# First attention: the features made by ScalarE and GpSimd instead of VectorE, and the rounding of the last layer's weights moved into the second attention

### What does this kernel compute?

```python
def _phi(x):                      # = max(x, 0) + exp(min(x, 0))
    return jax.nn.elu(x) + 1.0
x = layernorm(X); q, k, v = _phi(qkv[0]), _phi(qkv[1]), qkv[2]
S_t = S_{t-1} + k_t v_t^T ;  z_t = z_{t-1} + k_t          # along the sequence
out_t = (S_t^T q_t) / max(z_t . q_t, 1e-6) ;  X = X + out @ w_out
...
# last layer: three products with weights w_in, w1 (hidden) and w2 (experts)
```

### What does the change do?

Features: ACT now also makes relu(x) from PSUM into a new buffer `pos` (the old place of `qk`), and POOL adds `pos` and `ex` into `qk`, which has three places of its own. VectorE's stage is gone. PE's next q, k, v waits for ACT's three reads of bank 7 and not for the features. Rounding: `cut_high` and `cut_low` leave the pipeline of the first attention and run at the end of every third step of the second one (steps 4, 7, ..., 49) on the same two engines; PE waits for them before the last layer's first product.

```diff
-        qk = early[:, 3 * KV:3 * KV + C * 2 * D].rearrange("p (c a) -> p c a", c=C)
+        qk = sb("qk", [128, 3, 2 * D])
+        pos = early[:, 3 * KV:3 * KV + C * 2 * D].rearrange("p (c a) -> p c a", c=C)
...
+            def features(k, c, b):                                     # POOL
+                pool.wait_ge(s["s1_pos"], k + 1)
+                pool.wait_ge(s["s1_exp"], k + 1)
+                if k >= 3:
+                    pool.wait_ge(s["s1_mul"], k - 2)
+                    pool.wait_ge(s["s1_kv"], k - 2)
+                pool.tensor_tensor(qk[:, k % 3, :], pos[:, c, :], ex[:, c, :], ALU.add).then_inc(s["s1_phi"], 1)
...
-            chunks(pool, ((2, key_values), (7, root1), (2, cut_low), (2, last_root), (2, fold_out)))
+            chunks(pool, ((2, features), (2, key_values), (7, root1), (2, last_root), (2, fold_out)))
...
+            def last_weights(i):                                       # POOL; ACT alike, with cut_high
+                k = (i - 4) // 3
+                if i % 3 == 1 and 0 <= k < NT:
+                    cut_low(k, k % C, k // C)
+            a_steps(pool, (causal_zeros, choose, low_parts, root3, add_constants, last_weights), first=0)
...
                 if from_(k, 2):                                        # ACT, exponentials
                     act.wait_ge(s["s1_phi"], k - 1)
+                act.activation(pos[:, c, :], PS[:, 7, 0:2 * D], ACT.Relu).then_inc(s["s1_pos"], 1)
                 act.wait_ge(s["s1_rel"], k + 1)
                 act.activation(ex[:, c, :], neg[:], ACT.Exp, scale=-1.0).then_inc(s["s1_exp"], 1)
...
-            def features(k, c, b):                                     # DVE
-                if from_(k, 2):
-                    v.wait_ge(s["s1_kv"], k - 1)
-                    v.wait_ge(s["s1_mul"], k - 1)
-                v.wait_ge(s["s1_exp"], k + 1)
-                v.scalar_tensor_tensor(out=qk[:, c, :], in0=PS[:, 7, 0:2 * D], scalar=0.0,
-                                       in1=ex[:, c, :], op0=ALU.max, op1=ALU.add).then_inc(s["s1_phi"], 1)
...
                 if k >= 1:                                             # PE, project1
-                    pe.wait_ge(s["s1_phi"], k)
+                    pe.wait_ge(s["s1_rel"], k)
+                    pe.wait_ge(s["s1_vs"], k)
+                    pe.wait_ge(s["s1_pos"], k)
...
-            pe.wait_ge(s["w_split"], NT)                               # ahead of the first layer's experts
...
                 if i == NK - 1:                                        # PE, last step of the second attention
+                    pe.wait_ge(s["w_hi"], NT)
+                    pe.wait_ge(s["w_split"], NT)
                     hidden(0, (0, 1))
```

### What does the profiler show before the change?

One profiled execution on the slowest core, in us unless ns is written; L12 is line 12 of the kernel. 1 busy time (PEld: TensorE's weight loads), 2 busy tenths in 40 slices (PEclk: granted clock), 3 DMA queues, 4 the chain that ended last, 5 costly groups with the idle time before them and its releaser, 6 DMA issues.

```text
span 522.1 us, 9852 instructions
## 1 busy us (share of the span) xinstructions
PE 499.1 (96%) x3279; PEld 430.7 (82%) x3279; DVE 387.1 (74%) x1068; ACT 275.7 (53%) x700; POOL 199.2 (38%) x320
## 2 busy tenths in 40 slices
PE   8899999888999999999999999999999998999995
PEld 6455558676998998998998998999999987889784
DVE  5899996973776776776766766766778866689784
ACT  3345543875666666675675675665666563112110
POOL 5768884551222322322322322322311211446554
PEclk9999998999999999999999999999999999999999
DMA  6500000000000000000000000000000000000000
GB/s 178 198 23 23 24 16 1 1 1 1 1 1 1 2 1 1 3 1 1 2 2 0 1 2 2 0 3 1 2 1 0 3 1 1 0 22 11 10 21 20
DMA packets 7200, 7.62 MB, mean 15 GB/s; under 512 B 1904, under 2 KB 6320, under 8 KB 7152
## 3 DMA queue, kind: packets, MB, share of 16 engines
q1 hardware_dynamic: 7152, 7.01, 4.5%
HBM read 5.96 MB, written 1.05 MB: 13 GB/s over the span
## 4 chain that ended last, share of the span: by engine, by line
PE 77%; DVE 9%; POOL 4%; issue 3%; SPq 2%; ACT 2%; DMA 1%; POOLq 0%; DVEq 0%; ACTq 0%
PE PS L1583 16%; PE PS L282 13%; PE PS L284 13%; PE PS L283 13%; PE PS L1539 5%; PE PS L1541 3%; PE PS L1301 2%; PE PS L1552 2%; DVE mid L845 2%; PE PS L1330 1%; PE PS L1300 1%; POOL early L358 1%; DMA wstage<-in_wcut 1%; PE PS L1483 1%; SPq L302 1%
## 5 line engine op out<-in xcount | busy, mean ns | idle before, releaser
L455 POOL TENSOR_SCALAR_AFFINE_SELECT pT<-pT 128x256 f32<-128x256 f32 x128 | 49.2, 409 | 195.4 <-ACT pT L674 195.4
L686 ACT CAST q_hi<-PS 1x128 fp32r<-1x128 f32 x256 | 66.2, 259 | 90.7 <-PE PS L1552 88.3
L1583 PE MATMUL PS<-U,pT 128*128 128x129 f32 x768 | 96.3, 275 | 0.2 <-DVE X L1056 0.2
L1583 PEld LDWEIGHTS PS<-U,pT 128*128 128x128 f32 x768 | 91.5, 193 | 0.4 <-issue 0.4
L1056 DVE SCALAR_TENSOR_TENSOR X<-PS,rden,X 128x128 f32<-128x128 f32 x256 | 78.1, 347 | 4.5
L1028 DVE TENSOR_TENSOR q_lo<-PS,q_hi 128x512 fp32r<-128x512 f32 x64 | 44.3, 691 | 34.7 <-ACT q_hi L665 34.6
L1039 DVE TENSOR_REDUCE negm<-PS 128x2 f32<-128x512 f32 x64 | 44.3, 693 | 31.8 <-PE PS L1541 31.5
L674 ACT ACTIVATE pT<-PS 128x768 f32<-128x768 f32 x64 | 51.9, 812 | 20.5 <-PE PS L284 20.2
L1539 PE MATMUL PS<-x_hi,q_hi 128*128 128x256 f32 (+1 forms) x256 | 47.7, 297 | 0.0
L282 PE MATMUL PS<-q_lo,x_hi 128*128 128x512 f32 (+1 forms) x128 | 43.9, 343 | 0.5 <-ACT q_hi L686 0.5
L283 PE MATMUL PS<-q_hi,x_lo 128*128 128x512 f32 (+1 forms) x128 | 43.2, 337 | 0.0
(11 more groups left out here) (247 smaller groups left out, 1196.4 us busy)
## 6 DMA issues: line engine op xcount, KB each, us to landing
U<-in_wraw SPq DMA_DIRECT2D x4, 512.0 KB, 5.6
wstage<-in_wcut SPq DMA_DIRECT2D x16, 96.0 KB, 2.0
out<-X SPq DMA_DIRECT2D x7, 128.0 KB, 1.9
X<-in_x SPq DMA_DIRECT2D x1, 640.0 KB, 5.7
X<-in_x SPq DMA_DIRECT2D x1, 256.0 KB, 3.6
expand<-in_c_expand SPq DMA_DIRECT2D x1, 256.0 KB, 3.6
wqkv<-in_wqkv SPq DMA_DIRECT2D x1, 192.0 KB, 2.4
X<-in_x SPq DMA_DIRECT2D x1, 128.0 KB, 2.5
```

The source lines that it names most:

```text
L455: last = pool.affine_select(out=blk, in_=blk, compare_op=ALU.is_ge, fill=0.0, base=0, pattern=[[0, 2], [1, 128]], channel_multiplier=-1)
L686: last = act.copy(q_hi[0:1, k % RING, h, 128 * c:128 * c + 128], PS[row:row + 1, 1, 0:128])
L1583: last = pe.matmul(Y[:, h, c, :], pT[:, k % 2, o:o + 128], u129[:, p // 2 % RING, kt, 2 * (p % 2) + h, :], start=(kt == 0), stop=(kt == c))
```

### How long did it take before?

| what | value |
|---|---|
| median of 3 runs (lowest to highest) | 523.61 us (522.89 to 523.66) |
| profiled execution: its own time, its span | 523.84 us, 522.1 us |
| busy over the span: PE, DVE, ACT, POOL | 96%, 74%, 53%, 38% |
| granted TensorE clock, mean | 0.992 of full speed |
| `cut_low` on POOL (L366), one of 16 | 594 ns |
| feature addition on DVE (L839), one of 16 | 415 ns |
| relu on ACT (L529), one of 16 | 385 ns |
| longest wait of ACT for a staged weight (L541, at 21.35 us) | 1.86 us |

### What happened to the run time?

The kernel now needs 1.1% more time.

The changed kernel takes 529.03 us (median; 528.52 to 530.33) against 523.63 us before: a ratio of 1.0109, 95% interval 1.0095 to 1.0122. The forecast was 519.9 us with a range up to 522.8 us. The profiled execution took 530.33 us, the slowest of the four, and spans 528.6 us.

What follows compares the result with a forecast made beforehand. DVE and PE together bound the first attention, PE alone the second. From 523.6 us, 3 for the pace and 1.5 for the rounding came off and 0.8 was added: about 519.9 us, range 517.3 to 522.8 us.

Steps and rivals of the forecast that it cites:

- no longer waits for a busy DVE: First attention: POOL (GpSimd) no longer waits for DVE (VectorE) before multiplying keys and values; a gain without its own size.
- The step from VectorE's relief to the pace: First attention: DVE needs 8.13 us for two chunks, not 8.79; the period falls 0.3 to 0.5 us and is then PE's.
- the expected 2 to 3.5 us: First attention: gain from the period falling 0.3 to 0.5 us, over about seven pairs of chunks.
- 1.5 us of gain in the first attention: Moved rounding: some 1 us back at the start, about 0.5 us at the end, behind POOL's subtractions.
- 0.8 us of loss in the second: Second attention: 16 casts ahead of ACT's query copy may stall PE 0.1 to 0.2 us each, 0.5 to 1.5 in all.
- the 1 us booked for the start: Start of first attention: ACT stood 1.9 us for a staged weight, ahead of copies PE needs; some 1 us returns.
- The rival named in the prediction: Second attention: each cast delays query copy to scores fully, 5.4 us; first attention gains only 2 us; 527 us; slower 0.08.
- The trade of a 0.59 us subtraction for an addition: First attention, POOL: the rounding's 0.59 us subtraction leaves, an addition the size of the 0.615 us one comes.

### Why was the prediction wrong?

The forecast was 519.9 us and faster; measured were 529.03 us for 523.63.

**The main cause: a short VectorE instruction that GpSimd's long one holds.** In the first attention VectorE bounds each denominator from below with an operation of a tensor and a constant (the guard, 128 x 16 numbers, SBUF to SBUF). When it starts while GpSimd runs its key-value multiplication (2.19 us) it ends only with that, 0.02 to 0.03 us behind it: 2.0 to 2.14 us in six of 16 chunks and 1.26 us in one more, where a free guard takes 0.16. Two chunks thereby took 9.61 us for 8.79, with VectorE busy for 9.47 of them. With the guard made as a reduction over pairs of a sum and the constant, and nothing else changed but the place of the sums, every guard took 0.17 to 0.18 us, VectorE was busy 7.78 of 8.78 us, and the changed kernel took 521.50 us: 7.5 us less. The same form in the kernel before brought 0.16% (522.94 us), so what the reduction gains in the changed kernel is the hold and not a cheaper guard. The Trainium skill states the rule: SBUF — State Buffer, section "SBUF: two separate sides", calls the port pair that VectorE and GpSimd share an exclusive lock, which whoever starts first keeps for its whole instruction, and "Who interferes with whom" on that page counts `tensor_scalar` among the VectorE operations that can take it and says of `tensor_reduce` that on trn2 it never contends. The traces agree: 2.14 us for the one and 0.17 us for the other, each begun while GpSimd's same multiplication ran. They show one direction alone: where the guard began first, GpSimd's multiplication took 2.19 to 2.20 us, as elsewhere.

**Why the change met it.** The prediction counted it as a gain that GpSimd "no longer waits for a busy DVE" (VectorE). That wait was what kept the two apart: GpSimd's multiplication started behind VectorE's features, and the guard stood close behind these on VectorE, so it began 0.05 us ahead of GpSimd's instruction (53.24 and 53.29 us; 0.05 to 0.06 us in seven of 16 chunks). With the features on GpSimd its multiplication started 0.08 us ahead of the guard (49.92 and 50.00 us), and from 40 us on every second guard was held. This is the step that failed: it stood in the forecast as a gain alone, and what a GpSimd instruction does to a VectorE instruction beside it was put at nothing.

**The step from VectorE's relief to the pace.** The prediction took 0.66 us for two chunks off VectorE and let the pace fall from 8.79 to TensorE's busy time, some 8.46 us: TensorE's idle 0.34 us in two chunks was booked as waiting for VectorE, as the profile names it. It was waiting for ScalarE's copy of TensorE's own transposes of the normalised tokens, and so TensorE kept the pace, with 8.44 us of work and that wait. With the guard repaired and VectorE relieved two chunks took 8.78 us again, and VectorE waited 0.86 us of them for TensorE; with these transposes put earlier on top the 0.34 us went and two chunks took 8.50 us. Only in the two pairs of chunks ahead of the first such transposes did the relief show: 8.28 us each, for 8.51 and 8.82 before and 8.52 and 8.59 with the rounding alone moved. So the expected 2 to 3.5 us were not there even without the hold: moving only the rounding gives 521.57 us, and moving both with the repaired guard 521.50 us. And the last 0.28 us of pace brought the program nothing that can be measured (521.42 us).

**The rounding.** The terms were 1.5 us of gain in the first attention and 0.8 us of loss in the second. Alone the move gave 521.57 us, 0.42% (0.24 to 0.59%) less than before, about 2 us. The loss wasn't there: the second attention took 308.1 us for 308.0, with 16 casts of 0.356 us in ScalarE's queue. Where the gain comes from is open. In the one trace of that kernel the third multiplication by the queries starts no earlier than before (23.45 us for 23.26), so the 1 us booked for the start is not there; the last starts 0.69 us earlier (79.95 for 80.64), and the first routing instruction 1.73 us earlier (88.51 for 90.24), with a granted clock of 1.00 from 84 to 88 us for 0.89. The rival named in the prediction, casts that delay its chain by their whole length to 527 us, came out near the measured time and has no part in it.

**GpSimd's load.** The trade of a 0.59 us subtraction for an addition was right in kind: the addition takes 0.728 us (0.615 was assumed) plus 0.17 us until the multiplication behind it may start. It is why moving the features alone costs time, though its guards are held less: with the features moved and the rounding left in place GpSimd is full, two chunks take 9.47 us, and the program 529.82 us. That costs 3.4 us from the third multiplication by the queries on; another 2.4 us are lost between the first and the third, where TensorE waits 2.76 us for GpSimd and from 24 to 26 us is granted 0.50 of full speed (the level of 1.2 GHz) for 1.00 before.

**A smaller part.** Behind the last multiplication the changed kernel takes 10.37 us to the first routing instruction for 9.60. There 20 small logit matmuls take 3.50 us for 2.73, with 0.62 of full speed granted over them (90.83 to 94.20 us) for 0.83 (85.41 to 88.00 us), a mean of the levels 1.2 and 2.4 GHz. That is some 0.8 us of this one execution, the slowest of four (mean granted clock 0.990, the others 0.993 to 0.994). Whether it belongs to the change is not shown: with the reduced guard in the kernel before, at the old pace, the same stretch took 8.69 us, with 1.00 granted from 84 to 88 us for 0.89.

### What carries over to other kernels?

Before work moves between VectorE and GpSimd, list VectorE's operations of a tensor with a constant that read and write SBUF, and look at which instructions of GpSimd they can meet; a guard of 16 numbers can take nearly as long as the GpSimd instruction beside it (2.14 us of 2.19 here), and the profile books it as the guard's own duration, with no wait to be seen. If the two can't be kept apart by order, write the short one as a reduction. And where two engines look full, an idle time of the one is not a gain that relief of the other brings: find out first what really ends it.

### What did the runs show of the hardware that was not expected?

- A reciprocal of the same 128 x 16 numbers, SBUF to SBUF, is not held: it took 0.24 us at 51.52 us, inside a GpSimd multiplication that ran from 51.17 to 53.36 us. Between these two the hold goes by the operation, not by the operands alone.
- GpSimd's short instructions hold too: guards took 0.44 and 0.52 us, ending 0.03 to 0.04 us behind a subtraction of 0.59 us, with the features moved and the rounding left in place.
- Of two candidates for the release of a wait the profile named the wrong one: the 0.34 us put down to VectorE's multiplication went away when ScalarE's copy came earlier; TensorE then started at 45.34 us, while the multiplication of 1.36 us that began at 44.46 us was still running.
- TensorE's granted clock behind a stage can hide a gain of that stage: with the transposes earlier, 0.90 us at the last multiplication became 0.46 us at the first routing instruction, with 0.61 of full speed granted from 84 to 88 us for 0.86. That is one trace of each. Two kernels of the same pace, the one before with and without the reduced guard, show 1.00 and 0.89 there, so it isn't shown that the earlier end brought the lower clock.
